# Weighted values of eight heads: 16 products on row halves of the array, or 32 on its quarters

**Trace summary.** How to read it: one execution, slowest core, us unless ns; L and a number is a source line. 1 busy time by engine, 2 the same in 40 slices (tenths; PEclk the granted TensorE clock), 3 DMA queues, 4 the chain that set the end, 5 groups by cost and what they waited for, 6 DMA issues and landing times.

```text
span 61.9 us, 1497 instructions; the slowest of 8 cores (60.7 to 61.9 us)
## 1 busy us (share of the span) xinstructions
PE 54.7 (88%) x567; PEld 38.7 (63%) x567; DVE 37.8 (61%) x115; ACT 30.1 (49%) x90; POOL 13.5 (22%) x37
## 2 busy tenths in 40 slices
PE   2999819999989999999999999998999999979510
PEld 0333224767846996448999999687696885337200
DVE  3488038983987999699934454729629700477740
ACT  5334422144698337755275359985995021054100
POOL 6881000000026965019157000000000000000400
PEclk9999999999999999999999999999999999999996
DMA  0799998998999999999200000000000000000002
GB/s 0 166 103 257 287 257 234 396 278 292 379 368 249 326 339 315 286 346 334 87 10 5 0 11 0 0 0 0 0 11 0 0 0 0 0 0 0 0 0 85
DMA packets 3302, 8.38 MB, mean 135 GB/s; under 512 B 496, under 2 KB 1120, under 8 KB 3296
## 3 DMA queue, kind: packets, MB, share of 16 engines
q1 hardware_dynamic: 3296, 8.30, 45.9%
HBM read 8.17 MB, written 0.13 MB: 134 GB/s over the span
## 4 chain that ended last, share of the span: by engine, by line
PE 69%; DMA 10%; DVE 9%; issue 2%; ACT 2%; SPq 2%; DVEq 0%; ACTq 0%
PE bank L946 12%; DMA w_raw<-w_selfT 10%; PE bank L934 7%; PE bank L1001 6%; PE bank L875 4%; PE bank L901 4%; PE bank L955 3%; PE bank L986 3%; PE bank L1008 3%; PE bank L917 3%; PE bank L887 3%; PE bank L864 3%; PE bank L1070 2%; PE bank L1097 2%; PE bank L974 2%
## 5 line engine op out<-in xcount | busy, mean ns | idle before, releaser
L864 PE MATMUL bank<-warm_in 128*128 128x512 bf16 x30 | 9.7, 480 | 1.2 <-DVE warm_in L610 1.2
L946 PE MATMUL bank<-xc2T,Wq_sb 128*128 128x128 f32 x64 | 7.9, 276 | 0.0
L356 POOL TENSOR_TENSOR k_sq<-k_tok 128x512 f32<-128x512 f32 x4 | 4.7, 1189 | 14.3 <-ACT k_tok L408 14.3
L946 PEld LDWEIGHTS bank<-xc2T,Wq_sb 128*128 128x128 f32 x64 | 7.5, 192 | 0.4 <-issue 0.4
L864 PEld LDWEIGHTS bank<-warm_in 128*128 128x128 bf16 x30 | 3.3, 118 | 6.2 <-issue 3.7
L437 ACT ACTIVATE Pb<-bank,b_shift,q_ss 128x64 f32<-128x64 f32 x16 | 6.3, 411 | 0.0
L380 POOL TENSOR_TENSOR x2b<-x,bias_sb 128x256 f32<-128x256 f32 x1 | 0.7, 723 | 23.9 <-DVE gate L839 23.9
L363 POOL TENSOR_TENSOR k_tok<-k_tok,k_ss 128x512 f32<-128x512 f32 x4 | 4.1, 1040 | 5.5 <-DVE k_ss L538 5.5
L746 DVE COPY qT<-bank 128x512 f32<-128x512 f32 x4 | 2.8, 692 | 3.7 <-PE bank L946 3.7
L875 PE MATMUL bank<-Wk_sb,ctxT_sb 128*128 128x256 f32 x16 | 4.5, 398 | 0.0
L934 PE MATMUL bank<-Wo_sb,vT 128*64 128x256 f32 x32 | 4.5, 392 | 0.0
(11 more groups left out here) (193 smaller groups left out, 109.4 us busy)
## 6 DMA issues: line engine op xcount, KB each, us to landing
Wo_sb<-Wo SPq DMA_DIRECT2D x4, 512.0 KB, 15.3
Wq_sb<-Wq SPq DMA_DIRECT2D x4, 512.0 KB, 14.6
Wk_sb<-Wk SPq DMA_DIRECT2D x2, 512.0 KB, 8.4
Wv_sb<-Wv SPq DMA_DIRECT2D x2, 512.0 KB, 11.1
w_raw<-w_selfT SPq DMA_DIRECT2D x3, 256.0 KB, 4.5
ffn_sb<-ffn_w SPq DMA_DIRECT2D x1, 374.0 KB, 16.9
wp_raw<-w_projT SPq DMA_DIRECT2D x1, 256.0 KB, 9.2
bias_sb<-ffn_bias SPq DMA_DIRECT2D x1, 131.0 KB, 16.8
```

The lines of the kernel that those rows point to most:

```text
L356: pool.tensor_tensor(k_sq[:, chunk(j), :], k_tok[:, chunk(j), :], k_tok[:, chunk(j), :], ALU.mult).then_inc(k_sq_r, 1)
L864: pe.matmul(to[:], warm_in[:, 0:P], warm_in[:], start=True, stop=True)
L946: last = pe.matmul(at[j % 2][:, q * P:(q + 1) * P], Wq_sb[:, j, k, q * XD:(q + 1) * XD], xc2T[:, k, :], start=k == 0, stop=k == KT - 1)
```

**Timings so far.**

| | before |
|---|---|
| median of 3 runs (lowest, highest) | 63.92 us (63.49, 64.14) |
| the profiled execution's own time | 63.66 us |
| its span on the slowest core | 61.9 us (all cores 60.7 to 61.9) |
| TensorE busy | 54.7 us, 88% |
| VectorE, ScalarE, GpSimd busy | 37.8, 30.1, 13.5 us |
| granted TensorE clock, this core | 0.992 |
| products of `values_weighted` (L986) | 32 records, 2.0 us busy |

**Computes.**

```python
q = rmsnorm((hidden_states @ Wq).reshape(B, Sq, H, D), gq)
k = rmsnorm((encoder_hidden_states @ Wk).reshape(B, Skv, H, D), gk)
v = (encoder_hidden_states @ Wv).reshape(B, Skv, H, D)
scores = jnp.einsum('bqhd,bkhd->bhqk', q, k) * scale
attn = jax.nn.softmax(scores, axis=-1)
out = jnp.einsum('bhqk,bkhd->bqhd', attn, v)
return out.reshape(B, Sq, H * D) @ Wo
```

**Modification.**

`values_weighted` splits each product's 128 output channels into two halves. Each product then has 64 keys (rows of the array) and 64 channels (columns of the array), and writes 64 partitions of its bank; there are 32 products instead of 16. The order is: pair of heads, sequence, channel half, head of the pair. The semaphores are still incremented by the last product into each bank. Everything else is unchanged.

```diff
                 for hp in range(HP // 2):
                     for b in range(PAIR):
-                        for q, dst in enumerate((late_bank("u0"), pair[0])):
-                            last = pe.matmul(dst[:, hp * P + b * SEQ:hp * P + (b + 1) * SEQ], v_key[halves[q], b, hp, :],
-                                             PTb[halves[q], hp, halves[b]], start=True, stop=True)
-                            if hp == HP // 2 - 1 and b == PAIR - 1:
-                                last.then_inc((late_full, odd_mm)[q], 1)
+                        for d in range(2):
+                            for q, dst in enumerate((late_bank("u0"), pair[0])):
+                                channels = halves[d]
+                                last = pe.matmul(dst[channels, hp * P + b * SEQ:hp * P + (b + 1) * SEQ],
+                                                 v_key[halves[q], b, hp, channels], PTb[halves[q], hp, halves[b]],
+                                                 start=True, stop=True)
+                                if hp == HP // 2 - 1 and b == PAIR - 1 and d == 1:
+                                    last.then_inc((late_full, odd_mm)[q], 1)
```

**After the run.** The edit saved 1.0% of the run time.

| | before | after |
|---|---|---|
| median of 20 runs each (lowest, highest) | 63.64 us (62.92, 65.44) | 62.94 us (62.41, 68.81) |
| ratio to before | | 0.9895, 95% interval 0.9867 to 0.9923 |
| the profiled execution's own time, its span | 63.66, 61.9 us | 63.16, 61.1 us |
| TensorE busy in that span | 54.7 us | 53.2 us |

The change makes the kernel faster by 1.05%: 63.64 x (1 - 0.9895) = 0.67 us, interval 0.49 to 0.85. The medians beside it are those of all runs, a few of them disturbed; the ratio leaves the disturbed ones out.

A forecast was written before the change was run, and what follows sets the result against it. The prediction took TensorE to bound the kernel where the change acts. 64 records at 23 ns make 1.48 us instead of 1.93, and the 0.45 us saved passes whole: 63.92 - 0.45 = 63.5 us, range 63.0 to 64.1.

The forecast's parts named there:

- four places in turn: Weighted values: the quarters step over two row groups and two column halves like one existing group, so 23 ns a record.
- this term of the sum: Weighted values of the first eight heads: 64 records at 23 ns, 1.48 us instead of 1.93, 0.45 us less.
- The 23 ns: Price of a record, taken from the one group already using four places of the array: 0.74 us for 32.
- A record at 18 ns: Faster case for the weighted values: 1.15 us and a 63.1 us kernel; no row showed records so close.
- Its case for a slower kernel: Row halves give no second overlap for 64-row loads: 33 ns a record, 2.11 us, 0.18 us more, kernel 64.1 us.
- the path that sets the end: The chain of waits runs through the weighted values and the products behind, so the whole 0.45 us should reach the end.
- VectorE's reads: VectorE reads the two results at 46.39 and 47.00 us, both as soon as they exist; both shift with the products.
- The next dependence: ScalarE's last exponential ends at 47.24 us; VectorE's reciprocal, shifted by 0.45 to 47.75, still comes after it.
- Faster by over 1%: Outcome class for the whole kernel, given a chance of 0.25; within 1% had 0.65, slower by over 1% 0.10.

**Why the direction was right and the size too small.**

**The main cause.** The weighted values took 1.93 us of the chain that sets the end before the change and 1.09 us after it, because the stream now keeps four places of the array at work instead of two. With the very same 32 products reordered so that neighbours use only the two row halves, or only the two column halves, the group took 1.84 us both times and the kernel was not faster than before (ratios to it 1.0019 and 1.0037; the changed kernel has 0.9895). So neither the halved product nor its count is the gain, but the four places in turn.

**What a record costs.** A place is a row group of the array with a column group; each product leaves two records, each with its own load. The mean distance between records is 14.2 ns with four places of 64 loaded columns, 26 ns with two of 64, 54 ns with two of 128, and 99 ns with one of 128 (the kernel before with one row half at a time). Times the places this is 52 to 57 ns for a place that loads 64 float32 columns and 99 to 108 ns for one that loads 128. The single starts in the traces are more regular than these means: once a group runs, there is a round of one record for each place every 58 to 59 ns with 64 loaded columns, whether two places or four, and every 112 ns with 128, whether one place or two. The means of 26 and 99 ns are lower than half of 58 and than 112 mainly because in those orders the stream changes from one half to the other in its middle, and for some records there the starts are closer (55 ns where one place alone had 112). The load is what holds a place here, not the streaming: 32 records on two places of 64 loaded columns took 1.13 us with 64 streamed columns (the query's scores) and 1.10 with one (its sums of squares), 28 ns between records in both, in the trace before. Doubling the count with halved loads therefore costs nothing by itself, and every further place in turn is gained.

The Trainium skill, "TensorE: Matmul & The Clock Gate", section "LDWEIGHTS (loading the stationary operand)", has a load take its columns over 1.2 in ns, whatever the rows. By an estimate from that page a load is 107 ns for 128 columns and 53 for 64; the traces agree within 10%, with rounds of 112 and 58 to 59 ns, some 5 ns above the estimate in both. The Trainium skill, "TensorEngine Tiling (Array Packing)", section "Key Properties", says "Different tiles can execute LdWeights and Matmul in parallel"; the trace agrees, for row and column halves alike.

**Which step of the prediction failed.** It put 1.48 us on the changed group, as 64 records at 23 ns. The mechanism, four places in turn, was right; this term of the sum was mis-sized, and the group measured 1.09 us. The 23 ns came from the one group in the trace that already used four places, the self attention's scores: 0.74 us for 32 records. But that piece ends in a wait for its own last product, so it holds one record's whole way through the array, about 0.27 us, besides 31 short distances of (0.74 - 0.27) / 31 = 15 ns. Two such pieces were added up to make one of 64 records, and the fixed part was counted twice. With a wait put into the middle of the 32 new products their first burst took 0.74 us too, and the group took 1.41 us in the chain, close to the 1.48 forecast; without the wait it took 1.09. A record at 18 ns, which the prediction named and put aside because no row showed one, was even on the slow side: 1.09 us are 17 ns for each of the 64. Its case for a slower kernel, that row halves would give no second overlap and a record would cost 33 ns (2.11 us for the group), did not come: even with the row halves in turn alone the group took 1.84 us.

**Which steps held.** The group was on the path that sets the end: from its first record to the end of the cross attention's output the chain took 8.94 us before and 8.09 after, with all other pieces unchanged. VectorE's reads moved up with the products. The prediction had both of them start as soon as their data exist; that holds for the first only. Both results are complete at the end of the group, 46.36 us before the change, and the second read starts at 47.00 because VectorE is busy with the first until then. No price hung on it, since both moved by the same time. The next dependence, ScalarE's last exponential, was rightly named and rightly found not to bind, though the bigger gain left it only 0.14 us.

**The absolute time.** 63.5 us was forecast with 63.0 as the lower end, and 62.94 was measured. Part of the distance is the starting point: the forecast stood on a median of 63.92 us from 3 runs, where 20 runs gave 63.64. The saving itself was 0.67 us instead of the 0.45 forecast. Faster by over 1% had been given one chance in four, and at 1.05% (interval 0.77 to 1.33) it is what came, if barely.

**What stays open.** The group saved 0.84 us and the kernel 0.67, with an interval of 0.49 to 0.85, so the end may have gained all of it or up to 0.35 us less. Part of the difference lies outside the cores' spans: the runs of the kernel before took 1.73 to 1.81 us more than the span of their slowest core (24 runs on the chip of the experiments; 1.8 in the profiled execution here), those of the changed kernel 1.81 to 2.22, in the mean 2.01. The three kernels with the same 32 products in another order or with the wait had 1.73 to 2.28 as well, 1.90 to 2.01 in the mean, while the old 16 products one row half at a time had 1.74 to 1.79; so it seems to go with the 32 products and not with their order. Why was not tested. Inside the spans, in the profiled execution after the change the first product of the router took 0.68 to 0.73 us on three of the eight cores, where the other cores and all cores before had 0.58 to 0.60. With the row halves in turn two cores had it, with the column halves in turn and with the wait midway none. What causes it was not tested either.

**What to carry to other kernels.**

For small float32 products, count the places of the array that consecutive products use, and the columns that each loads: the distance between records was 0.8 to 0.9 ns for each loaded column, divided by the places in turn. The groups compared here stream at most as many columns as they load; others were not tested. Order the loops so that neighbours go round all row and column halves; here the order alone was worth 0.75 us of the group's 1.84. When a price per record is taken from a trace, look whether its piece ends in a wait, and take the fixed part (one record's own duration) out before scaling by the count.

**What the hardware showed that was not expected.**

The granted clock can fall though TensorE counts as busy throughout. With the 16 products before the change issued one row half at a time, the group took 3.32 us; within 0.7 us of its end, the clock on two of eight cores went from 1.00 (2.4 GHz) to 0.50 (1.2 GHz) for some 3.4 us of uninterrupted work. On the slowest core the two groups behind took 1.78 and 3.66 us instead of 1.01 and 2.79. The other six cores ran the same stretch at 1.00. All four runs of this order had two to four cores with a mean granted clock of 0.973 or less, on changing cores; in the profiled executions of the five other kernels no core was below 0.984. Since the slowest core sets the time, the kernel lost 4.4% where the 1.39 us that the group itself grew by are 2.2%. Which property of the stretch made the clock fall was not isolated.
